# First product of an expert layer in four 64x64 tiles instead of two 128x64 tiles

### What is the reference?

```python
# x: (32, 16, 16, 64) float32: 8192 tokens of 64 channels; everything is float32
u = _ln_c(x)                                    # (v - mean) / sqrt(var + eps) over the 64 channels
xbcdt = u @ W_in                                # 64 -> 128 + 16 + 16 + 8
x_ssm, B_ssm, C_ssm = ...                       # its first 128, next 16, next 16 columns
dt = softplus(xbcdt[..., 160:] + dt_bias)
V = x_ssm.reshape(B, L, 8, 16)
KV = einsum('bls,blhp->bhsp', B_ssm, V * (dt * A)[..., None])      # A = -exp(A_log)
y = einsum('bls,bhsp->blhp', C_ssm, KV) + V * D_param[None, None, :, None]
x = x + (layernorm(y) * ln_gamma + ln_beta) @ W_out                # 128 -> 64

t = _ln_t(x)                                    # tokens of 64 channels
top_w, top_i = top_k(t @ Wg + bg, 2)            # 8 experts, gate of the best two
w_dense = ...                                   # softmax(top_w) at top_i, zero elsewhere
for e in range(8):
    h = gelu(t @ W1[e] + b1[e])                 # 64 -> 256, the first product
    out = out + w_dense[:, e:e + 1] * (h @ W2[e] + b2[e])          # 256 -> 64, the second
x = x + out
```

### What was edited?

The transposes now place the high parts of the first 512 tokens in the upper 64 rows of xt and those of the last 512 in the lower 64 rows, in the first 512 columns; the low parts stand in the same way in the other 512 columns. A first product is made of matmuls with 64 rows and 64 weight columns: the two row halves take the two halves of the tokens and write to the two banks of z_p, the two column halves write to the two halves of the partitions. Three products are made, high x w_hi, low x w_hi and high x w_lo, with 12 matmuls of 512 columns; before there were 8 with 128 rows, which made all four products. The gate weights become block-diagonal, so that one 128x128 pass gives the logits of a tile of each half, with 12 matmuls of 16 columns for 16 of 8. At even steps two first products are issued, and the second piece of the odd step then follows without one ahead of it. wg2 is zeroed by GpSimd before it is loaded.

```diff
--- before.py
+++ after.py
@@ -87,15 +87,15 @@
         a_log = sb("a_log", [P, HEADS])
         neg_a = sb("neg_a", [P, HEADS])
         bg_b = sb("bg_b", [P, EXPERTS])
-        wg2 = sb("wg2", [P, EXPERTS])
+        wg2 = sb("wg2", [P, 2 * EXPERTS])
         w1_2 = sb("w1_2", [P, EXPERTS * HIDDEN])
         w2_s = sb("w2_s", [P, UNITS, C])
         b_r = sb("b_r", [UNITS + PAIRS, P])
         b_c = sb("b_c", [P, UNITS + PAIRS])
         w1_hi = sb("w1_hi", [P, EXPERTS * HIDDEN], F16)
         w1_lo = sb("w1_lo", [P, EXPERTS * HIDDEN], F16)
-        wg_hi = sb("wg_hi", [P, EXPERTS], F16)
-        wg_lo = sb("wg_lo", [P, EXPERTS], F16)
+        wg_hi = sb("wg_hi", [P, 2 * EXPERTS], F16)
+        wg_lo = sb("wg_lo", [P, 2 * EXPERTS], F16)
         wc_pad = sb("wc_pad", [C, IMAGES, P])
         wc_t = sb("wc_t", [P, IMAGES, 2 * C])
         wvd = sb("wvd", [C, D_INNER])
@@ -186,8 +186,8 @@
 
 
         conv_loaded, ffn_loaded = sem("conv_loaded"), sem("ffn_loaded")
-        wc_zero, consts, ident_zero, ident_ready = (
-            sem("wc_zero"), sem("consts"), sem("ident_zero"), sem("ident_ready"))
+        wg_zero, wc_zero, consts, ident_zero, ident_ready = (
+            sem("wg_zero"), sem("wc_zero"), sem("consts"), sem("ident_zero"), sem("ident_ready"))
         ident16_ready = sem("ident16_ready")
         wd_stored = sem("wd_stored")
         wd_spread = [sem(f"wd_spread{p}") for p in range(PAIRS)]
@@ -296,9 +296,10 @@
             sp.dma_start(b_r[UNITS:UNITS + PAIRS, :], b2.rearrange("(p s) d -> p (s d)", s=2)).then_inc(conv_loaded, 16)
             sp.wait_ge(conv_loaded, N_CONV)
             load_x(2)
+            sp.wait_ge(wg_zero, 1)
             for half in range(2):
                 rows = slice(half * C, (half + 1) * C)
-                sp.dma_start(wg2[rows, :], Wg).then_inc(ffn_loaded, 16)
+                sp.dma_start(wg2[rows, half * EXPERTS:(half + 1) * EXPERTS], Wg).then_inc(ffn_loaded, 16)
                 sp.dma_start(w1_2[rows, :].rearrange("p (e h) -> p e h", e=EXPERTS),
                              W1.rearrange("e d h -> d e h")).then_inc(ffn_loaded, 16)
             load_x(4)
@@ -332,6 +333,7 @@
         def _(pool):
             pool.memset(wc_pad[:, :, :], 0.0).then_inc(wc_zero, 1)
             pool.memset(ident[:, :], 0.0).then_inc(ident_zero, 1)
+            pool.memset(wg2[:, :], 0.0).then_inc(wg_zero, 1)
             pool.memset(ones[:, :], 1.0).then_inc(consts, 1)
             pool.memset(mean_w[:, :], 1.0 / D_INNER).then_inc(consts, 1)
             pool.memset(neg_half[:, :], -0.5).then_inc(consts, 1)
@@ -746,17 +748,21 @@
                 if g > 0:
                     pe.wait_ge(S["wdt_sbuf"], g)
                 for t in range(TILES):
-                    for rows in SIDES:
-                        ins = pe.transpose(xt_p[rows, t * P:(t + 1) * P], xs[:, t, rows], ident16[:, :])
+                    for part, cols in enumerate(SIDES):
+                        to = part * HALF + t % HT * P
+                        ins = pe.transpose(xt_p[SIDES[t // HT], to:to + P], xs[:, t, cols], ident16[:, :])
                 ins.then_inc(S["xt_psum"], 1)
 
             def logits(g):
 
                 pe.wait_ge(S["xt_sbuf"], g + 1)
-                for t in range(TILES):
-                    for w in (wg_hi, wg_lo):
-                        ins = pe.matmul(gate_bank(g)[:, t * EXPERTS:(t + 1) * EXPERTS], xt[g % 2][:, t * P:(t + 1) * P],
-                                        w[:, :], start=(t == 0 and w is wg_hi), stop=True, skip_group_check=True)
+                gates = gate_bank(g)[:, 0:TILES * EXPERTS].rearrange("p (s t e) -> p s t e", s=2, t=HT)
+                for t in range(HT):
+                    for part, w in ((0, wg_hi), (0, wg_lo), (1, wg_hi)):
+                        at = part * HALF + t * P
+                        ins = pe.matmul(gates[:, :, t, :], xt[g % 2][:, at:at + P],
+                                        w[:, :].rearrange("p (s e) -> p s e", s=2), start=(t == 0 and part == 0 and w is wg_hi),
+                                        stop=True, skip_group_check=True)
                 ins.then_inc(S["logits_psum"], 1)
 
             def turn_weights(g):
@@ -769,17 +775,17 @@
 
             def first_product(n):
 
+
                 g, block = n // UNITS, hidden_block(n)
                 if n >= 2:
                     pe.wait_ge(S["h_ready"], n - 1)
-                for k in range(GT // 512):
-                    for w in (w1_hi, w1_lo):
-                        for side in range(2):
-                            rows = slice(side * C, (side + 1) * C)
-                            cols = slice(block * P + side * C, block * P + (side + 1) * C)
-                            ins = pe.matmul(z_p[n % 2][rows, 512 * k:512 * k + 512], w[:, cols],
-                                            xt[g % 2][:, 512 * k:512 * k + 512], start=(w is w1_hi),
-                                            stop=(w is w1_lo))
+                for part, w in ((0, w1_hi), (1, w1_hi), (0, w1_lo)):
+                    for side in range(2):
+                        cols = slice(block * P + side * C, block * P + (side + 1) * C)
+                        for k, rows in enumerate(SIDES):
+                            ins = pe.matmul(z_p[n % 2][SIDES[side], HALF * k:HALF * (k + 1)], w[rows, cols],
+                                            xt[g % 2][rows, HALF * part:HALF * (part + 1)],
+                                            start=(part == 0 and w is w1_hi), stop=(w is w1_lo))
                 ins.then_inc(S["z_psum"], 1)
 
             def second_piece(q):
@@ -842,8 +848,9 @@
             pe.wait_ge(S["xt_sbuf"], 1)
             for n in range(GROUPS * UNITS + LAG):
                 g, c = n // UNITS, n % UNITS
-                if n < GROUPS * UNITS:
+                if n % 2 == 0 and n < GROUPS * UNITS:
                     first_product(n)
+                    first_product(n + 1)
                 if n == LAG + 2:
                     pe.wait_ge(S["wdt_sbuf"], 1)
                 if n >= LAG:
```

### What did one profiled run look like?

One profiled execution on the slowest core, in us unless ns is written; L12 is line 12 of the kernel. 1 busy time (PEld: TensorE's weight loads), 2 busy tenths in 40 slices (PEclk: granted clock), 3 DMA queues, 4 the chain that ended last, 5 costly groups with the idle time before them and its releaser, 6 DMA issues.

```text
span 342.9 us, 7539 instructions
## 1 busy us (share of the span) xinstructions
PE 295.4 (86%) x2868; PEld 153.3 (45%) x2868; DVE 233.0 (68%) x726; ACT 207.5 (61%) x299; POOL 147.5 (43%) x124
## 2 busy tenths in 40 slices
PE   0557414997999998999999998999999999999992
PEld 0536313653445553555455544545455444444431
DVE  5998575848987879988947567658574846551423
ACT  1263443764777697667676895576657666666550
POOL 4460504244648134753473145614731582441143
PEclk9999655998999999999999999999999999999996
DMA  3960000036008200550145011901370146109011
GB/s 80 227 139 2 2 0 0 4 96 155 2 4 201 50 2 31 129 124 2 32 121 130 3 32 47 203 3 32 85 169 0 32 102 149 32 4 242 5 33 31
DMA packets 17308, 23.44 MB, mean 68 GB/s; under 512 B 4836, under 2 KB 12664, under 8 KB 17272
## 3 DMA queue, kind: packets, MB, share of 16 engines
q1 hardware_dynamic: 16504, 22.87, 28.3%
q10 hardware_dynamic: 768, 0.09, 0.2%
HBM read 20.59 MB, written 2.36 MB: 67 GB/s over the span
## 4 chain that ended last, share of the span: by engine, by line
PE 63%; DVE 5%; issue 4%; POOL 2%; ACT 2%; POOLq 1%; DVEq 0%; ACTq 0%
PE bank L780 27%; PE bank L794 26%; PE bank L736 2%; PE bank L715 2%; POOL acc L393 2%; PE bank L664 1%; PE bank L690 1%; DVE wy L1145 1%; PE bank L750 1%; PE bank L810 1%; ACT L498 1%; PE bank L758 1%; ACT h L574 1%; DVE idx L1103 1%; DVE out_s L1163 1%
## 5 line engine op out<-in xcount | busy, mean ns | idle before, releaser
L574 ACT ACTIVATE h<-bank,b_c 128x1024 f32<-128x1024 f32 x128 | 142.6, 1117 | 77.1 <-PE bank L780 76.4
L794 PE MATMUL bank<-h,w_s 128*64 128x512 f32 x512 | 130.6, 592 | 1.4 <-DVE acc L1145 1.4
L393 POOL TENSOR_TENSOR acc<-acc,wy 128x512 f32<-128x512 f32 x48 | 62.6, 1304 | 136.5 <-DVE wy L1145 136.5
L780 PE MATMUL bank<-xt,w_hi 128*64 128x512 f16 x512 | 99.3, 384 | 0.0
L780 PE MATMUL bank<-xt,w_lo 128*64 128x512 f16 x512 | 98.8, 382 | 0.0
L1145 DVE SCALAR_TENSOR_TENSOR wy<-bank,b_c,wdb 128x512 f32<-128x512 f32 x48 | 35.9, 748 | 40.1 <-PE bank L794 40.0
L794 PEld LDWEIGHTS bank<-h,w_s 128*64 128x64 f32 x512 | 36.1, 137 | 26.2 <-issue 2.4
L780 PEld LDWEIGHTS bank<-xt,w_lo 128*64 128x64 f16 x512 | 29.4, 111 | 36.6 <-issue 23.2
L780 PEld LDWEIGHTS bank<-xt,w_hi 128*64 128x64 f16 x512 | 29.4, 111 | 35.9 <-issue 21.2
L900 DVE BATCH_NORM_STATS2 st<-x 128x6 f32<-128x64 f32 x128 | 17.7, 211 | 6.0 <-POOL x L378 5.0
L357 POOL TENSOR_TENSOR x<-x,bw 128x512 f32<-128x512 f32 x8 | 11.4, 1440 | 20.4 <-DVE xc L922 18.3
(11 more groups left out here) (134 smaller groups left out, 440.7 us busy)
## 6 DMA issues: line engine op xcount, KB each, us to landing
wdb<-wd_rows SPq DMA_DIRECT2D x64, 256.0 KB, 5.6
out_dram<-out_s SPq DMA_DIRECT2D x8, 256.0 KB, 2.3
w<-in_L_ffn_W_dram SPq DMA_DIRECT2D x2, 512.0 KB, 6.4
x<-in_x_dram SPq DMA_DIRECT2D x2, 256.0 KB, 3.5
x<-in_x_dram SPq DMA_DIRECT2D x1, 512.0 KB, 3.7
w_s<-in_L_ffn_W_dram SPq DMA_DIRECT2D x1, 512.0 KB, 6.7
wd_rows<-wdt SPq DMA_DIRECT2D x8, 32.0 KB, 1.8
w_vbd<-in_L_conv_W_in_dram ACTq DMA_DIRECT2D x2, 36.0 KB, 3.1
```

What stands on the lines that cost most here:

```text
L393: pool.tensor_tensor(to, to, wy[unit % WBUFS][:, :], ALU.add).then_inc(S["acc_added"], 1)
L574: act.activation(h32[n % BUFS][:, :], z_p[n % 2][:, :], ACT.Gelu, bias=b_c[:, block:block + 1], scale=1.0 / WSCALE).then_inc(S["h_ready"], 1)
L780: ins = pe.matmul(z_p[n % 2][rows, 512 * k:512 * k + 512], w[:, cols], xt[g % 2][:, 512 * k:512 * k + 512], start=(w is w1_hi), stop=(w is ...
L794: ins = pe.matmul(y_p[half][side * C:(side + 1) * C, :], w2_s[:, hidden_block(n), :], h32[n % BUFS][:, half * HALF:(half + 1) * HALF], sta ...
```

### What were the times without the change?

| | |
|---|---|
| time, median of 3 runs | 343.33 us (342.57 to 343.72) |
| the profiled execution's own time | 344.82 us |
| its span in the profile | 342.9 us |
| TensorE (PE) busy | 295.4 us, 86% of the span |
| TensorE weight loads (PEld) | 153.3 us, 45% |
| VectorE (DVE) busy | 233.0 us, 68% |
| ScalarE (ACT) busy | 207.5 us, 61% |
| GpSimd (POOL) busy | 147.5 us, 43% |
| chain of waits that ended last | PE 63%: L780 27%, L794 26%; DVE 5% |
| mean granted TensorE clock | 0.953 |

### What was predicted before the run?

The prediction took TensorE to bound the loop of 128 hidden blocks. Its terms summed as 343.3 - 27.5 (turns) + 12.8 (shape changes) + 3 (waits) = 331.6 us, say 331, with 318 to 341 in 8 of 10 cases.

### What happened to the run time?

Change in run time: -2.3%.

| | before | after |
|---|---|---|
| time, median | 343.52 us (342.57 to 343.77) | 335.41 us (334.64 to 335.64) |
| span in the profile | 342.9 us | 333.1 us |
| mean granted TensorE clock | 0.953 | 0.950 |

The ratio is 0.9765 (95% interval 0.9739 to 0.979): 8.1 us faster. The forecast was 331 us, 318 to 341. These are lines of the page of the kernel after; L786 is the first product, L800 the second.

The account below looks back on a forecast made before the run.

Parts of the forecast that it names:

- one turn of 0.215 us less in each of 128 blocks: First products on TensorE's chain: four turns of two matmuls become three of four, 0.215 us less each, 27.5 us in all.
- changes of tile shape: Each pair of blocks goes from 128x64 to 64x64 tiles and back: 128 changes at 0.1 us take 12.8 us back.
- The quadrants overlap: In the first product, the four quadrants run together, so each first product falls by 0.215 us.
- The forecast's way to a slower kernel: First product's quadrants overlap only two by two: six turns for four add 55 us, about 400 us; slower 0.13.
- The pairing would save a second such price: Between first products and second pieces: without pairing the blocks, the 12.8 us for shape changes would be twice that.
- Transposes stay as they are: The transposes on TensorE stay as they are in cost: 0 us.
- Logits stay as they are: The logits on TensorE stay as they are in cost: 0 us.
- Waits: Around 90 and 130 us VectorE is nearly full, so a shorter first product buys little there: 3 us taken off.

### Why was the prediction right in direction and range, and 4 us too low?

The kernel went from 343.5 to 335.4 us. **The main cause of the gain is that four 64x64 matmuls run in the time of two 128x64 ones; the main cause of its smallness is the price of changing the tile shape, which took back 12.6 us**: with the same three turns in the old 128x64 shape the kernel took 322.9 us.

| term | predicted | shown |
|---|---|---|
| one turn of 0.215 us less in each of 128 blocks | -27.5 us | a turn of four starts 0.21 us after the last |
| changes of tile shape | +12.8 us | +12.6 us |
| transposes | 0 | +1.9 us (1.2 us by the traces) |
| logits, 12 matmuls for 16 | 0 | -0.7 us |
| waits, and the clock near 82 us | +3 us | about +5.6 us, what is left of the sum |
| change of the time | -12 us (to 331) | -8.1 us (to 335.4) |

The column on the right goes one way through the kernels: first fewer turns in the old shape, then the new shape.

**The quadrants overlap: right.** The forecast's way to a slower kernel, quadrants running two by two for 400 us, did not come. Four matmuls start together on two row halves and two column halves, and four more 0.21 us later. The Trainium skill, "TensorEngine Tiling (Array Packing)", section "Restrictions and Gotchas", says that different row tiles can't use one PSUM bank at the same time; the change gives each row half a bank of its own, and its four matmuls do start together. No run here put both row halves in one bank.

**Changes of shape: right in sum by luck, as two errors cancelled.** The forecast took 0.1 us for each of 128 changes, from a border between other shapes. Measured is 0.27 to 0.28 us for a way in and out where TensorE is never kept waiting, that is 0.14 us each and 17.6 us for 64 pairs. In the kernel it came to 12.6 us. Part of the difference is that some borders were crossed in the kernel before too: where a group's 128x128 work stands behind a second piece, that piece already took 0.96 us for 0.86, and behind the 16 128x128 matmuls that turn a group back into tokens the first product started after 0.56 us in both kernels. The rest is hidden where TensorE waits for other engines. The distance from one group's logits to the next's, with three turns in the old and in the new shape, shows where: the new shape adds 1.8 to 2.0 us in four of the six full groups (eight ways in and out), 1.1 to 1.3 us in the two others, where TensorE waits for VectorE, and nothing in the first twelve blocks.

That the price belongs to the shape is shown twice: with three turns per block taking the shape away saved 12.6 us, with the same transposes and logits; with four turns per block the new shape stood at 356.9 us (one run) against 343.1 us for the old one with the same pairing, 13.8 us, and the new order of the transposes, 1.2 to 1.9 us, is a part of that. The change of number type between f16 and f32 is not the cause: in the old shape the same f16 and f32 products follow each other at 0.86 us each, with nothing lost between. The Trainium skill, same page, section "Tiling Modes", says that changing the tiling mode, and not just the tile, drains TensorE. The traces fit that: a way in and out costs 0.27 us, and matmuls of one shape follow each other without a loss. They do not show the drain itself.

**The pairing would save a second such price: right.** With it undone the kernel took 348.6 us, slower than the kernel before; a block then takes 1.78 us for 1.505 us of turns. The pairing without the new tiles changed nothing (343.1 us, ratio 0.9978, 0.9949 to 1.0007).

**Transposes stay as they are: wrong.** The forecast counted them and did not look at the order of their targets. Before, neighbours wrote to different halves of the PSUM partitions; after, eight in a row write to the same half. The 16 transposes and the way into the next product rose from 0.45 to 0.80 us, in each of the 7 groups whose transposes stand in the loop. Issued alternately again they took 0.54 us, and the kernel 333.5 instead of 335.4 us.

**Logits stay as they are: nearly.** With 12 matmuls in place of 16 they took 0.32 us in place of 0.41 in each of the later groups, about 0.7 us in all.

**Waits: too small, and put in the wrong place.** The forecast took 3 us off because VectorE is busy for 9.6 of 10 us around 90 and 130 us. Around 90 us that costs nothing: TensorE is busy for 10.00 of 10 us before and after. Where TensorE lost time is seen in two places. The first is the head of the loop, which the forecast took to begin at about 84 us; it begins at 60. The weighing of the first unit there waits for a chain whose length does not change. The timeline of VectorE, the weighing before and after:

```profile
70.00 0.28 DVE L1125 TENSOR_TENSOR wd<-hw 128x64 f32<-128x64 f32 x1
...
79.34 0.75 DVE L1145 SCALAR_TENSOR_TENSOR acc<-bank,b_c,wdb 128x512 f32<-128x512 f32 x1
```

```profile
70.33 0.27 DVE L1132 TENSOR_TENSOR wd<-hw 128x64 f32<-128x64 f32 x1
...
77.91 1.11 DVE L907 BATCH_NORM_STATS2 st<-x 128x6 f32<-128x64 f32 x8 [4.21 <-POOL x L380]
...
79.67 0.75 DVE L1152 SCALAR_TENSOR_TENSOR acc<-bank,b_c,wdb 128x512 f32<-128x512 f32 x1
```

From the finished gates to the first weighing it is 9.3 us in both, and 4.2 of them VectorE stands idle for GpSimd's add. That idle time is not all to be had: a transfer that spreads the gates over the partitions ends at nearly the same time, and in the kernel before with its first products issued in pairs it is what the weighing waits for:

```profile
79.93 0.75 DVE L1146 SCALAR_TENSOR_TENSOR acc<-bank,b_c,wdb 128x512 f32<-128x512 f32 x1 [0.19 <-DMA wdb<-wd_rows]
```

The logits of the second group, behind the twelfth block, start at 90.3 us before and 89.6 after; with three turns of the old shape, where twelve blocks should bring 2.6 us, they start at 90.0. So the early blocks brought almost nothing.

The second place is in the second and the fourth group, where ScalarE changes its function for the softplus. The timeline of ScalarE after, and of VectorE and TensorE in the same stretch:

```profile
121.58 1.14 ACT L576 ACTIVATE h<-bank,b_c 128x1024 f32<-128x1024 f32 x1
122.74 1.28 ACT L500 ACT_TABLE_LOAD   x1
...
124.43 1.28 ACT L502 ACT_TABLE_LOAD   x1
...
126.05 1.28 ACT L576 ACT_TABLE_LOAD   x1
127.35 2.12 ACT L576 ACTIVATE h<-bank,b_c 128x1024 f32<-128x1024 f32 x2
```

```profile
126.07 0.29 DVE L1021 TENSOR_TENSOR dt<-zmax,lz 128x128 f32<-128x128 f32 x1 [1.20 <-ACT lz L502]
```

```profile
127.34 0.28 PE L738 MATMUL bank<-rg,ut 128*64 128x192 bf16 x2 [0.61 <-DVE out_s L1170]
...
128.13 0.28 PE L738 MATMUL bank<-rg,ut 128*64 128x192 bf16 x2 [0.27 <-DVE lg L1097]
...
133.48 0.30 PE L773 MATMUL bank<-ident,wd 128*64 128x128 f32 x1 [0.92 <-DVE wd L1132]
```

Between two Gelus 5.8 us pass, but TensorE's waits are for VectorE: VectorE stands 1.2 us for the softplus, is busy without a break from there to 133.5 us, and what TensorE needs of it, the sums of the output and the next gates, lies in that stretch. What the waits would be without the change of function is not shown. For a Gelu TensorE waited only 0.2 us, and only with three turns of the old shape.

With these three turns, the distance from one group's logits to the next's fell by 3.2 to 3.3 us in the other four of the six full groups. That is all that could be had: 16 blocks are worth 3.44, the logits 0.10 more, the transposes 0.25 less. In the two groups it fell by 2.2 us. The head's loss of about 2.3 us and these two of about 1.1 us each make 4.5 of the 5.6 us. Up to 1 us more is probably the clock: for about 3.4 us near 82 us the granted clock is 0.50 in the profiled execution of the changed kernel, and the one of its four executions with a higher mean clock (0.956 for 0.950 or 0.951) took 334.6 us for 335.2 to 335.6. The profiled execution of the kernel before has the same stretch, but it took 344.8 us, 1.3 us more than the median. This split is read from traces; no run took either wait or the half clock away.

### What carries over to other kernels?

A smaller tile that fills all quadrants pays by the turns that it saves less a fixed price for each border to work of another shape. Price the borders first (here 0.27 us for a way in and out against 0.43 us saved in a pair of blocks), put equal shapes side by side, and look for a way to keep one shape throughout. When a layout changes, read the order of the targets of every producer too: neighbours on the same half of the array cost 1.2 to 1.9 us here with not one instruction added. And take a saving per step only for the steps that the engine really bounds; here the steps near the start of the loop gave almost nothing, and 16 steps around a change of ScalarE's function a third less than the others.

### What did the runs show of the hardware?

- In and out of the 64x64 shape, between second pieces in 128x64 tiles, took 0.27 to 0.28 us, whether a first product had three turns or four, and whether one or two stood between the borders. By distances between starts, about 0.10 us is on the way in (16 matmuls of 192 columns ahead of a first product took 0.77 us in place of 0.67) and the rest on the way out.
- The second product feels it inside: behind a 64x64 first product its eight turns took 1.77 us up to the next 128x64 work, behind a 128x64 one 1.72.
- Sixteen 128x64 transposes of 128 columns took 0.45 us with their targets alternating between the two partition halves; with eight in a row on one half 0.80 us, of which 0.09 us was the border behind them.
- 1.5 times the matmuls in the first product, each with a weight load, did not slow its turns: weight loads were busy 153.3 us before and 134.1 us after.
- A stretch of about 3.4 us near 82 us at a granted clock of 0.50 (1.2 GHz) stands in the profiled executions of the kernel before, of the changed kernel and of the one with three turns in the old shape, and not in those of the other four kernels; the work of TensorE just ahead of it does not tell them apart (1.08 of 2 us busy in the kernel before, with the first products in pairs too).
